# The place of Gelu's second input product in TensorE's order, in a fused mixer and mixture-of-experts block

### What does this kernel compute?

```python
xBC = zxbcdt[..., D_INNER:D_INNER + CHANNELS]
conv = conv1d(xBC, conv_w, taps=4) + conv_b            # causal, 384 channels: x, B and C
conv = jnp.maximum(conv, 0) + prelu_a * jnp.minimum(conv, 0)
Y, _ = _ssd(x, A_t, Bmat, Cmat, L // 4)                # scan over 4 chunks of 128 tokens
out = Y.reshape(Bsz, L, D_INNER)
u2 = jax.nn.gelu(u @ W_in2.T, approximate=False)       # 256 channels, made as 2 x 128
h = u2 * out                                           # the gating product
hn = (h - mu) / jnp.sqrt(var + LN_EPS) * ln_g + ln_b
return hn @ W_in3.T
```

### Which lines change?

TensorE's second half of Gelu's input product goes directly behind the last two taps of B and C. It then runs ahead of the scan's fourth chunk and of the router's transposes; before, it ran behind both, directly ahead of the turning back. No other engine's list changes.

```diff
@@ -1107,12 +1107,11 @@
                     project_dt(*a)
                 if has(b, 1):
                     conv_bc(*f, (2, 3))
+                    gelu_in(*f, 1)
                 if has(b, 0):
                     scan(b, r, q, 3)
                 if has(b, -1):
                     h2_tr(*t)
-                if has(b, 1):
-                    gelu_in(*f, 1)
                 if has(b, 0):
                     turn_back(b, r, q)
                 if has(b, -1):
```

### What does the profiler show before the change?

One profiled execution on the slowest core, in us unless ns is written; L12 is line 12 of the kernel. 1 busy time (PEld: TensorE's weight loads), 2 busy tenths in 40 slices (PEclk: granted clock), 3 DMA queues, 4 the chain that ended last, 5 costly groups with the idle time before them and its releaser, 6 DMA issues. The chain is left out here.

```text
span 699.8 us, 18221 instructions
## 1 busy us (share of the span) xinstructions
PE 587.6 (84%) x5034; PEld 511.5 (73%) x5034; DVE 553.1 (79%) x2152; ACT 479.3 (68%) x1229; POOL 430.7 (62%) x456
## 2 busy tenths in 40 slices
PE   6679999999999999999999963079999999999300
PEld 3467888878788887888788753079999999989300
DVE  2646898899889888998898775468998989989275
ACT  2576787878777787878787742068888888878300
POOL 2112327767676766677668667617777777767574
PEclk9879999999999999999999965579999999999755
DMA  6152335444442543444334621367777777767199
GB/s 211 56 152 99 116 93 153 142 135 119 157 135 86 175 157 118 131 136 156 105 108 148 166 73 43 108 166 190 208 195 203 207 197 200 201 186 193 43 385 334
DMA packets 89654, 108.19 MB, mean 155 GB/s; under 512 B 11330, under 2 KB 66244, under 8 KB 87540
## 3 DMA queue, kind: packets, MB, share of 16 engines
q1 hardware_dynamic: 70708, 81.68, 40.9%
q0 software_dynamic: 8768, 18.24, 7.6%
q10 hardware_dynamic: 10112, 7.49, 3.3%
HBM read 77.27 MB, written 23.80 MB: 144 GB/s over the span
## 5 line engine op out<-in xcount | busy, mean ns | idle before, releaser
L1635 POOL DMA_INDIRECT pair_out<-yb,target x144 | 145.5, 1010 | 60.5 <-issue 45.3
L718 POOL DMA_INDIRECT lists<-ext,pos x128 | 131.7, 1029 | 34.8 <-issue 34.1
L791 ACT ACTIVATE seg<-csb,cs 128x128 f32<-128x128 f32 x256 | 81.5, 391 | 24.9 <-DVE wts L1250 24.1
L90 PE MATMUL bank<-hs_hi,w_up_hi 128*128 128x256 f32 x288 | 88.4, 307 | 0.6
L92 PE MATMUL bank<-hs_hi,w_up_lo 128*128 128x256 f32 x288 | 81.9, 284 | 0.0
L91 PE MATMUL bank<-hs_lo,w_up_hi 128*128 128x256 f32 x288 | 81.8, 284 | 0.0
L1710 PE MATMUL bank<-wo_sb,act_t 128*128 128x128 f32 x576 | 76.6, 276 | 2.9 <-DVE act_t L1754 2.9
L90 PE MATMUL bank<-tap_x_hi,h_hi 128*128 128x256 f32 x256 | 74.6, 292 | 0.0
L92 PE MATMUL bank<-tap_x_hi,h_lo 128*128 128x256 f32 x256 | 73.3, 286 | 0.0
L91 PE MATMUL bank<-tap_x_lo,h_hi 128*128 128x256 f32 x256 | 73.2, 286 | 0.0
L1710 PEld LDWEIGHTS bank<-wo_sb,act_t 128*128 128x128 f32 x576 | 70.6, 192 | 3.5 <-DVE act_t L1754 1.8
(11 more groups left out here) (259 smaller groups left out, 1752.9 us busy)
## 6 DMA issues: line engine op xcount, KB each, us to landing
w1b<-w SPq DMA_DIRECT2D x72, 258.0 KB
csb<-cs_rows SPq DMA_DIRECT2D x16, 1024.0 KB, 4.7
xb<-lists SPq DMA_DIRECT2D x72, 132.0 KB
pair<-pair_out SPq DMA_DIRECT2D x16, 512.0 KB, 9.9
ecs<-ecs_rows SPq DMA_DIRECT2D x32, 192.0 KB
xa<-u SPq DMA_DIRECT2D x16, 256.0 KB, 4.6
xr<-u SPq DMA_DIRECT2D x16, 256.0 KB
c_both<-bc_t SPq DMA_DIRECT2D x32, 128.0 KB
```

Of the source, the lines that this page charges most:

```text
L90: pe.matmul(out, left_hi, right_hi, start=start, stop=False)
L718: pool.indirect_dma_start(out=g.lists, out_offset=bass.IndirectOffsetOnAxis(ap=pos[q][:, k, c:c + 1], axis=0), in_=ext[:, c, :], in_offset ...
L791: last = act.activation(seg[c % 2][:, h, :], csb[q][:, m, :], ACT.Relu, bias=cs[q][:, m:m + 1])
L1635: pool.indirect_dma_start(out=g.pair_out, out_offset=bass.IndirectOffsetOnAxis(ap=target[q][:, s:s + 1], axis=0), in_=yb[q][:, s, :], in_o ...
```

### How fast was the old version?

| | |
|---|---|
| median of 3 runs | 703.12 us (702.46 to 706.0) |
| the profiled execution | 701.56 us |
| its span | 699.8 us |
| TensorE (PE) busy, whole span | 587.6 us, 84% |
| VectorE (DVE) busy, whole span | 553.1 us, 79% |
| ScalarE (ACT) busy, whole span | 479.3 us, 68% |
| 200 to 300 us, in the mixer: PE, DVE, ACT busy | 96.67, 89.41, 77.11 us |
| granted TensorE clock from 200 to 300 us | 1.00 |

### What happened to the run time?

The changed kernel takes 706.80 us (median of 20 runs, 705.04 to 710.38); the kernel before, on the same chip, 702.55 us (median of 20 runs, 698.37 to 706.30). The profiled execution has a span of 704.7 us, against 699.8 us before.

What follows compares the result with a forecast made beforehand. The prediction took a mixer loop running through TensorE and VectorE in turn to set each step's end. 15 steps x 0.69 us = 10.4 us, added to 703.1 us, gave 713.5 us, between 709.5 and 716.5 us.

Steps and rivals of the forecast that it cites:

- a loop without slack: Mixer loop through TensorE and VectorE in turn: scan's fourth chunk, VectorE's gating product, TensorE's turning back; claimed no slack on either.
- The forecast of 0.69 us for this term: Gelu's three matmuls ahead of the scan's fourth chunk, 0.23 us each, delay chunk, gating product and turning back by 0.69 us.
- One of its premises: Ahead of the turning back TensorE sat idle for 8.6 us, in 16 waits, until the gating product was there.
- the step behind it: What follows on both engines hangs on gating product and turning back, so each of 15 steps grows 0.69 us: 10.4 us.
- The prediction's strongest way to the other side: TensorE's small waits behind the turning back absorb the delay; some 0.15 us a step stay, 705.4 us; within 0.5%: 0.10.

### Why was the prediction half right?

The time rose because the moved product delays the scan's fourth chunk on a loop without slack. Gelu's second input product takes 0.69 us on TensorE, three matmuls at a pitch of 0.23 us. Behind the chunk it ran while TensorE had to wait for VectorE's gating product anyway; ahead of it, the chunk, the gating product and the turning back all come later. The wait of TensorE's matmuls at the turning back rose from 0.8 to 13.0 us over the mixer. In a step from its middle VectorE's idle time ahead of the gating product rose from 0.75 to 1.46 us, and the stretch from the router's choice to the next gating product from 14.03 to 14.74 us. The forecast of 0.69 us for this term, on the loop through both engines, held. One of its premises was misread: the 8.6 us for which TensorE was said to sit idle ahead of the turning back were waits of weight loads (8.3 us), and its matmuls waited 0.3 us. The delay came through all the same, because the filling ended about when the gating product did: the turning back began 0.06 us behind it.

What failed was the step behind it: that everything that follows on both engines hangs on the delayed gating product and turning back, so that a step grows by the whole 0.69 us and the kernel by 10.4 us. A step grew by 0.38 us and the kernel by 4.3 us (702.55 to 706.80). The main cause of the smaller rise is GpSimd: its scatters of the router's rows and its decay products for the scan don't hang on the gating product. They kept their place while VectorE's chain of small operations behind that product moved back, and so fell on other operations of the chain: the stretch from the gating product to the router's choice, for which TensorE had been waiting, shrank from 9.56 to 9.11 us. The balance of that step is +0.71 - 0.45 = +0.26 us. Over the 15 steps it is 0.38 us, as the choice did not come that much earlier in every one: on average over the 14 steps from the second gating product on, the stretch to the choice fell by 0.27 us (9.35 to 9.08) and the one from the choice rose by 0.63 us (14.05 to 14.67). The prediction's strongest way to the other side had named the place, TensorE's waits for the choice and the convolved x with VectorE catching up, but with 0.15 us left a step and a chance of one in ten. It lacked the cause, and it counted the wait for the convolved x as slack, which stayed at 2.3 us.

Two pairs of runs show the cause. With GpSimd's work made to wait for the fourth chunk, in both orders, it stands in one place against VectorE's chain, and the two orders took 703.67 and 713.69 us: 10.0 us, nearly the forecast. With GpSimd's decay products held back until the router's choice was made, which takes them out of the way of VectorE's chain, the order of before took 696.47 us, 4.8 us less than without the wait in the same series of runs, and the changed one 704.38 us, some 1.2 to 2.4 us less: 7.9 us apart. The order of before had more delay of this kind to lose: the choice came 1.19 us earlier in it, and 0.56 us earlier in the changed order.

That these stretches overlap can be seen in the lengths. Before, one 128x16 product of two operands in on-chip memory (SBUF) took 0.56 us and one of 128x32 0.66 us while GpSimd's decay products ran; with the decay products out of the way the same two took 0.18 and 0.19 us. They ended at nearly the times of GpSimd's own pieces: the second at 260.40 + 0.66 = 261.06 us, the decay products at 259.81 + 1.19 = 261.00 us. After the change the reciprocal, with one operand, ran in that window at 0.24 us, against 0.25 us with the decay products out of the way, and lost nothing; that this is why the window cost less there fits, but no run separates it.

The Trainium skill, "SBUF — State Buffer", section "SBUF: two separate sides", says that VectorE and GpSimd share a port pair under an exclusive lock, which a VectorE operation with two SBUF inputs has to contend for against a GpSimd operation that reads SBUF, and that the one that starts first keeps it for its whole instruction while the other is blocked. By that rule the two-operand products stop until a decay product ends and the reciprocal does not: the trace agrees, with 0.66 us against 0.19 us for the one and 0.24 us for the other.

The 0.45 us of that step splits into two parts. The decay products cost the chain 1.19 us before and 0.56 us after, 0.63 us less. Against that, the chain of the changed order is still 0.18 us longer with the decay products held back in both. There one operation at the end of the last scatter takes 0.40 us, as it took 0.39 us without the hold; in the order of before it took 0.17 us, ahead of that scatter. Why it is slow there, with one operand, no run shows.

### What carries over to other kernels?

A short independent product belongs behind the piece that another engine waits for, where it fills the wait for that engine's answer, and not ahead of it; the price here was its length, 0.69 us in a loop without slack. When one engine's chain is moved, ask which engines do not move with it: their work then meets the chain elsewhere, and the collisions change size. The rows to add up are whole stretches of the loop, here gating product to choice and choice to next gating product, and not only the delay at the place of the edit.

### What did the runs show of the hardware that was not expected?

VectorE's smallest operations, 0.16 to 0.19 us when undisturbed, took 0.36 to 0.66 us around GpSimd's products of 0.6 us each, and two such products cost a dependent chain 1.2 us in one alignment and 0.56 us in another, 0.75 us apart. A wait that only holds GpSimd back until a chain of VectorE is done made the kernel before 4.8 us faster, ratio 0.9937; a wait that shifts GpSimd's work of half a step by some 0.2 us made it slower, ratio 1.0034.
